# Turning and projecting inside a panel, with another order of VectorE's and ScalarE's work, in a graph layer

## The chip, the cores and the metric

One core of a Trainium2 chip. The metric is the device time of a run in microseconds; the kernel before has a median of 448.06 us in 3 runs.

## The reference

x is 4096 x 256, adj 4096 x 4096, all float32.

```python
h = jnp.maximum(_layernorm(x, axis=-1), 0.0)
rowsum = adj.sum(axis=1)
d_inv_sqrt = jnp.where(rowsum > 0, rowsum ** (-0.5), 0.0)
normalized_adj = d_inv_sqrt[:, None] * adj * d_inv_sqrt[None, :]
out = jax.nn.relu((normalized_adj @ h) @ W + b)
return x + out
```

## The kernel before

The kernel projects first (h W) and then multiplies by adj, whose transposed blocks come from memory in slots of 1 MB. The 32 blocks of 128 columns are taken in ten steps: steps 0 to 3 are narrow (2 blocks), steps 4 to 9 wide (4 blocks). In each step TensorE goes through 8 panels of 512 rows; a wide panel is 24 products of 128x128 by 128x512, as each of adj and G (the scaled h W) is held as a rounded part and a rest, and three of the four cross products are taken. ScalarE casts a slot to its rounded part `hi` and VectorE subtracts to get the rest `lo`, two slots ahead of TensorE. Meanwhile ScalarE sums the rows of adj for the next step (1 MB pieces `nat`), GpSimd makes the scales `s` of them and VectorE makes G. Panels 0 and 1 stay in PSUM; the other six share two pairs of banks with the turnings and projections, and VectorE gathers each panel into `acc` (gather). In steps 4 to 7 a chunk of x (512 rows) is normalised (take_stats, centre), turned by TensorE behind panel 4 and projected behind panel 6; the last step also turns the row factors d.

Of the kernel before, what the change touches and what calls it, by code (L numbers as in the profile page):

```python
# [20 lines left out]
BW = PW // P  # L21
# [12 lines left out]
HELD = 2  # L34


def panel_order(k):
    return list(range(HELD, NP)) + list(range(HELD)) if k == LAST else list(range(NP))

# [14 lines left out]

def nat_table():

    spread = {(2, 4): (2, 2, 0, 0), (2, 8): (3, 3, 2, 0), (4, 8): (2, 2, 1, 1, 1, 1, 0, 0)}
    table, m = [], 2 * WIDTHS[0]
    for k in range(LAST):
        for count in spread[WIDTHS[k], 2 * WIDTHS[k + 1]]:  # L60
            table.append(range(m, m + count))
            m += count
    return table + [range(0)] * (len(SLOTS) - len(table))


NATS = nat_table()


def slot_done(g):
# [15 lines left out]
def build(nc, x, x_t, adj, adj_t, w, b, out):  # L85
# [11 lines left out]
    with ExitStack() as ctx:  # L97
# [116 lines left out]


        uses = {}
        freed = []

        def use(key, signal, count):
            uses[key] = len(freed)  # L220
            freed.append((signal, count))

        for c in range(AHEAD):
            use(("turn", c), hT_ready, c + 1)
        gathered = 0
        for k in range(STEPS):
            for pos, i in enumerate(panel_order(k)):
                if i >= HELD:
                    gathered += 1
                    use(("panel", k, i), taken, gathered)  # L230
                if AHEAD <= k < NP and pos == 4:
                    use(("turn", k), hT_ready, k + 1)
                if AHEAD <= k < NP and pos == 6:
                    use(("project", k), hW_ready, k - RAW + 1)
                if k == LAST and pos % 2 == 0:
                    use(("d_row", pos // 2), d_row_ready, pos // 2 + 1)

        def pair_of(key):
            return moved[uses[key] % ROT]

        def chunk_product(c):
            return held[c % 2] if c < AHEAD else pair_of(("project", c))
# [6 lines left out]
        @block.sync  # L249
        def _(sp):  # L250
            def load_x(c):
                if c >= AHEAD:
                    sp.wait_ge(G_ready, G_count(BW * (c - 1) - 1))
                sp.dma_start(h(c), x[c]).then_inc(x_landed[c % AHEAD], DMA)

            def load_nat(m):
                at_least(sp, nat_summed, m - LN + 1)
                sp.dma_start(nat[m % LN][:, :], adj_rows[m // 2, m % 2]).then_inc(nat_landed[m % LN], DMA)

            def load_slot(g):  # L260
                if g in (2, 3):
                    sp.wait_ge(h_turned, 2 * (g - 1))
                at_least(sp, lo_ready, pieces(g - LA))
                sp.dma_start(at[g % LA][:, :, :], adj_t[g]).then_inc(at_landed[g % LA], DMA)

            load_x(0)
            load_x(1)
            sp.dma_start(w_sb[:, :, :], w.rearrange("(f p) n -> p f n", p=P)).then_inc(w_landed, DMA)
            load_x(2)
            load_x(3)  # L270
            for m in range(2 * WIDTHS[0]):
                load_nat(m)
            load_slot(0)
            load_slot(1)
            sp.dma_start(b_sb[:, :], b).then_inc(b_landed, DMA)
            order = panel_order(LAST)
            for g, (k, q, _) in enumerate(SLOTS):
                if k == LAST and q == 1:
                    sp.wait_ge(nat_summed, 2 * NB)
                    sp.wait_ge(G_ready, G_count(NB - 1))  # L280
                    for pos in range(LX):
                        sp.dma_start(x_out(pos), x_t[order[pos]]).then_inc(x_out_landed[pos], DMA)
                if q == 2 and AHEAD <= k < NP:
                    load_x(k)
                for m in NATS[g]:
                    load_nat(m)
                if g + 2 < len(SLOTS):
                    load_slot(g + 2)
            for pos in range(NP - 1):
                sp.wait_ge(out_ready, pos + 1)  # L290
                sp.dma_start(out[order[pos]], x_out(pos)).then_inc(stored[pos % LX], DMA)
                if pos + LX < NP:
                    sp.wait_ge(stored[pos % LX], DMA * (pos // LX + 1))
                    sp.dma_start(x_out(pos), x_t[order[pos + LX]]).then_inc(x_out_landed[pos % LX], DMA)
            for f in range(FD):
                sp.wait_ge(out_ready, NP + f)
                sp.dma_start(out[order[NP - 1], :, f, :],
                             x_out(NP - 1)[:, f, :]).then_inc(stored[(NP - 1) % LX], DMA)
            for e in range(LX):
                pieces_stored = len(range(e, NP, LX)) + (FD - 1 if e == (NP - 1) % LX else 0)  # L300
                sp.wait_ge(stored[e], DMA * pieces_stored)

        @block.scalar
        def _(act):
# [24 lines left out]
            def round_raw(c):  # L329

                act.wait_ge(hW_done, c + 1)
                nc.scalar.copy(G[:, BW * c:BW * (c + 1), 0, :],
                               held[c][:, :, :].rearrange("p a (t f) -> p (a t) f", f=D)).then_inc(raw_hi_made, 1)

            def take_product(c):
                act.wait_ge(hW_done, c + 1)
# [25 lines left out]
            take_product(3)  # L362
            round_slot(1)
            for g, (k, q, _) in enumerate(SLOTS):
                for m in NATS[g]:
                    sum_nat(m)
                if g + 2 < len(SLOTS):
                    round_slot(g + 2)
                if AHEAD <= k < NP and q == 5:
                    take_turned(k)  # L370
                if AHEAD <= k < NP and q == 7:
                    take_product(k)
                if k == LAST:
                    if q == 0:
                        act.wait_ge(b_landed, DMA)
# [9 lines left out]
        def _(pool):  # L385
# [67 lines left out]
            scale_of(0)  # L453
            rstd_of(1)
            scale_of(1)
            rstd_of(2)
            rstd_of(3)
            for k in range(LAST):
                first = FIRST[k + 1]
                for t in range(WIDTHS[k + 1]):  # L460
                    if AHEAD <= k < NP and t == 2:
                        mean_of(k)
                        rstd_of(k)
                    scale_of(first + t)
            for pos in range(NP):
                widen(pos)

        @block.vector
        def _(dve):
# [12 lines left out]
            def rest_of_raw(c):  # L482
                dve.wait_ge(raw_hi_made, c + 1)
                tiles = slice(BW * c, BW * (c + 1))
                nc.vector.tensor_tensor(out=G[:, tiles, 1, :],
                                        in0=held[c][:, :, :].rearrange("p a (t f) -> p (a t) f", f=D),
                                        in1=G[:, tiles, 0, :].bitcast(F32), op=ALU.subtract).then_inc(raw_ready, 1)

            def make_G(j):
# [79 lines left out]
                for c in range(2):  # L569
                    subtract(g, c)  # L570
            for g, (k, q, panels) in enumerate(SLOTS):
                n = len(panels)
                for m in NATS[g - 1] if g else ():
                    if m % 2 and m // 2 >= RAW * BW:
                        make_G(m // 2)
                if AHEAD <= k < NP and q == 3:
                    take_stats(k)
                if n == 1 and g + 2 < len(SLOTS):
                    subtract(g + 2)
                if AHEAD <= k < NP and q == 4:  # L580
                    centre(k)
                if k == LAST and q >= 1:
                    add_x(q - 1)
                for p in range(n):
                    gather(k, q * n + p)
                    if n == 2 and NARROW[SLOTS[g + 2][0]]:
                        subtract(g + 2, p)
                if n == 2 and not NARROW[SLOTS[g + 2][0]]:
                    subtract(g + 2)
                if k == LAST:  # L590
                    scale_rows(q)
            for f in range(FD):
# [2 lines left out]
        @block.tensor  # L595
        def _(pe):
            def pair_free(key):
                n = uses[key] - ROT
                if n >= 0:
                    signal, count = freed[n]  # L600
                    pe.wait_ge(signal, count)

            def turn(c):
# [9 lines left out]
            def project(c):  # L613
                half = BW // 2
                if c >= AHEAD:
                    pair_free(("project", c))
                elif c >= 2:
                    pe.wait_ge(raw_ready, c - 1)
                pe.wait_ge(hT_ready, c + 1)
                for a in range(2):  # L620
# [8 lines left out]
            def multiply(k, pos, i, g, p):  # L629
# [10 lines left out]
                for c, f in outer:  # L640
# [15 lines left out]
                    mm = nc.tensor.matmul(into[:, f, :], small, hi[g % RING][:, t, :], start=False, stop=ends)  # L656
                    if (k, pos) == (LAST, NP - 1) and c == WIDTHS[k] - 1:
                        mm.then_inc(half_done, 1)
                if (k, pos) != (LAST, NP - 1):
                    mm.then_inc(panel_done, 1)  # L660

            def turn_d(r):
                key = ("d_row", r)
                pair_free(key)
                for a in range(2):
                    pe.wait_ge(d_wide_ready, 2 * r + a + 1)
                    for t in range(BW):
                        mm = nc.tensor.transpose(pair_of(key)[:, a, t * P:(t + 1) * P], d_wide(2 * r + a, t),  # L668
                                                 ident[:, :])
                mm.then_inc(d_turned, 1)  # L670

            pe.wait_ge(consts_made, 1)
            turn(0)
# [8 lines left out]
            for g, (k, q, panels) in enumerate(SLOTS):  # L682
                for p, i in enumerate(panels):
                    pos = q * len(panels) + p
                    multiply(k, pos, i, g, p)
                    if AHEAD <= k < NP and pos == 4:
                        turn(k)
                    if AHEAD <= k < NP and pos == 6:
                        project(k)
                    if k == LAST and pos % 2 == 0:  # L690
                        turn_d(pos // 2)


# [24 lines left out]
```

## Time and profile before

| | |
|---|---|
| time, median of 3 | 448.06 us (446.04 to 470.11) |
| the profiled execution's own time | 448.08 us |
| its span | 446.2 us |
| TensorE busy | 402.6 us (90%) |
| VectorE busy | 279.8 us (63%) |
| ScalarE busy | 281.2 us (63%) |
| GpSimd busy | 138.8 us (31%) |
| DMA queue q1, share of 16 engines | 81.5% (147.07 MB) |
| mean granted TensorE clock | 0.969 |

The busy time of an engine is the sum over its instructions; a matmul's record overlaps the next one's, so TensorE's share says that it was seldom empty, not that it ran at its peak. The span is the time of one execution on the chip as the profiler saw it.

### The profile page before, as it was taken

What the parts mean: (1) busy time and instruction counts of PE and PEld (TensorE: products, weight loads), DVE (VectorE), ACT (ScalarE), POOL (GpSimd) and SP (SyncE); (2) the same over time, 40 slices, a digit from 0 to 9 for tenths busy, and PEclk for the clock granted to TensorE, in tenths of its full rate; (3) what the DMA queues carried; (4) which work ended last, traced back from release to release, by engine and by line L of the source; (5) the groups of instructions that cost most, each with busy time, mean ns of one, the idle gap of its engine ahead of it and who ended that gap; (6) DMA issues with size and microseconds to landing.
All of it is one profiled execution on the core that took longest, in us unless ns stands there. A gap on an engine that the chain in (4) does not pass through costs nothing.

```text
span 446.2 us, 4943 instructions
## 1 busy us (share of the span) xinstructions
PE 402.6 (90%) x1760; PEld 331.7 (74%) x1760; DVE 279.8 (63%) x279; ACT 281.2 (63%) x245; POOL 138.8 (31%) x303
## 2 busy tenths in 40 slices
PE   2998899999798839999699988999799999999995
PEld 2876688888587638888588866888578888877784
DVE  6354868685764764546663564646645567769974
ACT  2898686778777843878249681596715975355443
POOL 4377050503311350135301271021800424134450
PEclk9999899999999969999899996999979999999999
DMA  8999999999999994499927999089990999676543
GB/s 321 399 412 378 391 387 381 402 358 387 425 423 420 419 420 173 187 426 422 420 100 277 425 422 419 11 335 421 423 374 2 380 425 413 245 281 183 201 181 142
DMA packets 22472, 147.39 MB, mean 330 GB/s; under 512 B 2608, under 2 KB 2864, under 8 KB 6064
## 3 DMA queue, kind: packets, MB, share of 16 engines
q1 hardware_dynamic: 22448, 147.07, 81.5%
q8 instruction: 14, 0.23, 0.2%
q14 instruction: 10, 0.08, 0.0%
HBM read 142.87 MB, written 4.19 MB: 330 GB/s over the span
## 4 chain that ended last, share of the span: by engine, by line
PE 64%; DMA 10%; DVE 8%; ACT 6%; issue 6%; POOL 5%; SPq 0%; DVEq 0%; POOLq 0%; ACTq 0%
PE moved L654 14%; PE moved L655 14%; PE moved L656 14%; DMA at<-in_adj_t 5%; PE held L656 5%; PE held L654 5%; PE held L655 5%; DMA nat<-in_adj 5%; ACT nat L307 3%; PE moved L624 3%; PE moved L609 2%; DVE lo L512 2%; DVE stats L473 2%; DVE acc L527 1%; ACT hi L320 1%
## 5 line engine op out<-in xcount | busy, mean ns | idle before, releaser
L654 PE MATMUL moved<-hi,G 128*128 128x512 f32 x384 | 154.8, 403 | 11.7 <-DVE acc L527 7.1
L655 PE MATMUL moved<-lo,G 128*128 128x512 f32 x384 | 152.4, 397 | 0.0
L656 PE MATMUL moved<-hi,G 128*128 128x512 f32 x384 | 152.2, 396 | 0.0
L315 ACT CAST hi<-at 128x2048 fp32r<-128x2048 f32 x48 | 91.7, 1910 | 74.4 <-PE moved L656 62.5
L512 DVE TENSOR_TENSOR lo<-at,hi 128x2048 fp32r<-128x2048 f32 x48 | 109.9, 2291 | 44.6 <-ACT hi L315 44.5
L307 ACT ACTIVATE nat<-nat 128x2048 f32<-128x2048 f32 x64 | 122.3, 1914 | 20.3 <-DMA nat<-in_adj 20.1
L527 DVE TENSOR_TENSOR acc<-moved,acc 128x1024 f32<-128x1024 f32 x54 | 65.8, 1222 | 66.7 <-PE moved L656 66.6
L654 PEld LDWEIGHTS moved<-hi,G 128*128 128x128 f32 x384 | 74.3, 194 | 30.3 <-DVE acc L527 9.3
L656 PEld LDWEIGHTS moved<-hi,G 128*128 128x128 f32 x384 | 73.9, 192 | 15.8
L655 PEld LDWEIGHTS moved<-lo,G 128*128 128x128 f32 x384 | 73.9, 193 | 15.2
L424 POOL TENSOR_TENSOR row_sum<-part 128x1 f32<-128x1 f32 x32 | 7.7, 240 | 200.8 <-ACT nat L307 200.7
L508 DVE SCALAR_TENSOR_TENSOR lo<-at,s,hi 128x1024 fp32r<-128x1024 f32 x32 | 40.4, 1279 | 16.9 <-ACT hi L320 16.9
L654 PE MATMUL held<-hi,G 128*128 128x512 f32 x128 | 50.0, 390 | 0.9 <-DVE lo L508 0.9
L656 PE MATMUL held<-hi,G 128*128 128x512 f32 x128 | 49.8, 389 | 0.0
L655 PE MATMUL held<-lo,G 128*128 128x512 f32 x128 | 49.8, 389 | 0.0
L320 ACT ACTIVATE hi<-at,s 128x1024 fp32r<-128x1024 f32 x32 | 35.2, 1144 | 16.0 <-issue 14.0
L441 POOL TENSOR_SCALAR turned<-ident,d 128x128 f32<-128x128 f32 x32 | 26.0, 816 | 29.3 <-PE moved L668 27.0
L654 PEld LDWEIGHTS held<-hi,G 128*128 128x128 f32 x128 | 24.0, 188 | 6.1 <-issue 1.3
L656 PEld LDWEIGHTS held<-hi,G 128*128 128x128 f32 x128 | 24.0, 188 | 5.0
L655 PEld LDWEIGHTS held<-lo,G 128*128 128x128 f32 x128 | 24.0, 188 | 5.0
L609 PE MATMUL moved<-ident,turned 128*128 128x128 f32 x32 | 6.9, 387 | 18.2 <-DVE turned L479 18.2
L428 POOL TENSOR_TENSOR row_pow<-row_safe,minus_half 128x1 f32<-128x1 f32 x32 | 22.3, 698 | 2.7
(50 smaller groups left out, 275.8 us busy)
## 6 DMA issues: line engine op xcount, KB each, us to landing
nat<-in_adj SPq DMA_DIRECT2D x64, 1024.0 KB, 11.9
at<-in_adj_t SPq DMA_DIRECT2D x64, 1024.0 KB, 10.8
nat<-in_x_t SPq DMA_DIRECT2D x6, 512.0 KB, 3.6
out<-nat SPq DMA_DIRECT2D x5, 512.0 KB, 2.6
at<-in_x SPq DMA_DIRECT2D x4, 512.0 KB, 5.0
turned<-in_x SPq DMA_DIRECT2D x4, 512.0 KB, 8.5
turned<-in_x_t SPq DMA_DIRECT2D x2, 512.0 KB, 4.5
out<-turned SPq DMA_DIRECT2D x2, 512.0 KB, 2.9
```

The source lines that it names most:

```text
L307: nc.scalar.activation(nat[m % LN][:, :], nat[m % LN][:, :], ACT.Copy, accum_out=part[:, m // 2, m % 2:m % 2 + 1]).then_inc(nat_summed, 1)
L315: nc.scalar.copy(hi[g % RING][:, :, :], at[g % LA][:, :, :]).then_inc(hi_ready, 1)
L320: nc.scalar.activation(hi[g % RING][:, 2 * c:2 * c + 2, :], at[g % LA][:, 2 * c:2 * c + 2, :], ACT.Copy, scale=s[:, j:j + 1]).then_inc(hi_ ...
L428: then(nc.gpsimd.tensor_tensor(out=row_pow[:, one], in0=row_safe[:, one], in1=minus_half[:, 0:1], op=ALU.pow))
L441: wide = nc.gpsimd.tensor_scalar(d_wide(pos, t), ident[:, :], 0.0, d[:, j:j + 1], ALU.mult, ALU.add)
L508: nc.vector.scalar_tensor_tensor(out=lo[g % RING][:, tiles, :], in0=at[g % LA][:, tiles, :], scalar=s[:, j:j + 1], in1=hi[g % RING][:, til ...
L512: nc.vector.tensor_tensor(out=lo[g % RING][:, :, :], in0=at[g % LA][:, :, :], in1=hi[g % RING][:, :, :].bitcast(F32), op=ALU.subtract).the ...
L527: nc.vector.tensor_tensor(out=own, in0=pair[:, :, :], in1=own, op=ALU.add).then_inc(taken, 1)
L609: mm = nc.tensor.transpose(pair_of(key)[:, f, t * P:(t + 1) * P], h(c)[:, t, f * P:(f + 1) * P], ident[:, :])
L654: nc.tensor.matmul(into[:, f, :], big, hi[g % RING][:, t, :], start=begins, stop=False)
L655: nc.tensor.matmul(into[:, f, :], big, lo[g % RING][:, t, :], start=False, stop=False)
L656: mm = nc.tensor.matmul(into[:, f, :], small, hi[g % RING][:, t, :], start=False, stop=ends)
```

## The change

- TensorE's turning of chunk c moves from behind panel 4 into the middle of panel 5; the projection from behind panel 6 into the middle of panel 6; the last step's turnings of d from behind an even panel into its middle. Each uses the pair of banks that the panel around it does not use, and waits for that pair's last user.
- VectorE in wide steps: the subtraction for the slot after next comes first, then statistics and centring, then G; G of a tile is made up to two slots after its sums (before: one slot).
- ScalarE in wide steps: the cast of the slot comes ahead of the sums. The queue loads the slot ahead of the pieces to be summed. The projection is copied out in slot 6 (before: 7).
- The sums of a wide step are spread 1, 2, 1, 1, 1, 1, 1, 0 over its slots (before: 2, 2, 1, 1, 1, 1, 0, 0), those of step 3 2, 3, 3, 0 (before: 3, 3, 2, 0).
- GpSimd's rstd of chunks 2 and 3 comes behind the scales of steps 1 and 2.

```diff
@@ -34,6 +34,12 @@
 HELD = 2
 
 
+def chunk_of(k):
+
+    c = k
+    return c if AHEAD <= c < NP else None
+
+
 def panel_order(k):
     return list(range(HELD, NP)) + list(range(HELD)) if k == LAST else list(range(NP))
 
@@ -54,7 +60,7 @@
 
 def nat_table():
 
-    spread = {(2, 4): (2, 2, 0, 0), (2, 8): (3, 3, 2, 0), (4, 8): (2, 2, 1, 1, 1, 1, 0, 0)}
+    spread = {(2, 4): (2, 2, 0, 0), (2, 8): (2, 3, 3, 0), (4, 8): (1, 2, 1, 1, 1, 1, 1, 0)}
     table, m = [], 2 * WIDTHS[0]
     for k in range(LAST):
         for count in spread[WIDTHS[k], 2 * WIDTHS[k + 1]]:
@@ -64,6 +70,20 @@
 
 
 NATS = nat_table()
+
+
+def scale_slots():
+
+    table = {}
+    for g, (k, q, _) in enumerate(SLOTS):
+        for m in NATS[g]:
+            if m % 2 and m // 2 >= RAW * BW:
+                last = BASE[k + 1] - 1
+                table.setdefault(min(g + 2, last), []).append(m // 2)
+    return table
+
+
+MADE = scale_slots()
 
 
 def slot_done(g):
@@ -214,29 +234,30 @@
 
 
         uses = {}
-        freed = []
-
-        def use(key, signal, count):
-            uses[key] = len(freed)
-            freed.append((signal, count))
+        over = [None] * ROT
+
+        def use(key, pair, signal, count):
+            uses[key] = (pair, over[pair])
+            over[pair] = (signal, count)
 
         for c in range(AHEAD):
-            use(("turn", c), hT_ready, c + 1)
+            use(("turn", c), c % ROT, hT_ready, c + 1)
         gathered = 0
         for k in range(STEPS):
             for pos, i in enumerate(panel_order(k)):
                 if i >= HELD:
+                    use(("panel", k, i), gathered % ROT, taken, gathered + 1)
                     gathered += 1
-                    use(("panel", k, i), taken, gathered)
-                if AHEAD <= k < NP and pos == 4:
-                    use(("turn", k), hT_ready, k + 1)
-                if AHEAD <= k < NP and pos == 6:
-                    use(("project", k), hW_ready, k - RAW + 1)
+                c = chunk_of(k)
+                if c is not None and pos == 5:
+                    use(("turn", c), gathered % ROT, hT_ready, c + 1)
+                if c is not None and pos == 6:
+                    use(("project", c), gathered % ROT, hW_ready, c - RAW + 1)
                 if k == LAST and pos % 2 == 0:
-                    use(("d_row", pos // 2), d_row_ready, pos // 2 + 1)
+                    use(("d_row", pos // 2), gathered % ROT, d_row_ready, pos // 2 + 1)
 
         def pair_of(key):
-            return moved[uses[key] % ROT]
+            return moved[uses[key][0]]
 
         def chunk_product(c):
             return held[c % 2] if c < AHEAD else pair_of(("project", c))
@@ -280,11 +301,14 @@
                     sp.wait_ge(G_ready, G_count(NB - 1))
                     for pos in range(LX):
                         sp.dma_start(x_out(pos), x_t[order[pos]]).then_inc(x_out_landed[pos], DMA)
-                if q == 2 and AHEAD <= k < NP:
-                    load_x(k)
+                if q == 2 and chunk_of(k) is not None:
+                    load_x(chunk_of(k))
+                if not NARROW[k]:
+                    if g + 2 < len(SLOTS):
+                        load_slot(g + 2)
                 for m in NATS[g]:
                     load_nat(m)
-                if g + 2 < len(SLOTS):
+                if NARROW[k]:
                     load_slot(g + 2)
             for pos in range(NP - 1):
                 sp.wait_ge(out_ready, pos + 1)
@@ -362,14 +386,19 @@
             take_product(3)
             round_slot(1)
             for g, (k, q, _) in enumerate(SLOTS):
-                for m in NATS[g]:
-                    sum_nat(m)
+                c = chunk_of(k)
+                if NARROW[k]:
+                    for m in NATS[g]:
+                        sum_nat(m)
                 if g + 2 < len(SLOTS):
                     round_slot(g + 2)
-                if AHEAD <= k < NP and q == 5:
-                    take_turned(k)
-                if AHEAD <= k < NP and q == 7:
-                    take_product(k)
+                if c is not None and q == 5:
+                    take_turned(c)
+                if not NARROW[k]:
+                    for m in NATS[g]:
+                        sum_nat(m)
+                if c is not None and q == 6:
+                    take_product(c)
                 if k == LAST:
                     if q == 0:
                         act.wait_ge(b_landed, DMA)
@@ -453,15 +482,15 @@
             scale_of(0)
             rstd_of(1)
             scale_of(1)
-            rstd_of(2)
-            rstd_of(3)
             for k in range(LAST):
                 first = FIRST[k + 1]
                 for t in range(WIDTHS[k + 1]):
-                    if AHEAD <= k < NP and t == 2:
-                        mean_of(k)
-                        rstd_of(k)
+                    if t == 2 and chunk_of(k) is not None:
+                        mean_of(chunk_of(k))
+                        rstd_of(chunk_of(k))
                     scale_of(first + t)
+                if 2 <= k + 2 < AHEAD:
+                    rstd_of(k + 2)
             for pos in range(NP):
                 widen(pos)
 
@@ -569,24 +598,27 @@
                 for c in range(2):
                     subtract(g, c)
             for g, (k, q, panels) in enumerate(SLOTS):
-                n = len(panels)
-                for m in NATS[g - 1] if g else ():
-                    if m % 2 and m // 2 >= RAW * BW:
-                        make_G(m // 2)
-                if AHEAD <= k < NP and q == 3:
-                    take_stats(k)
-                if n == 1 and g + 2 < len(SLOTS):
+                c = chunk_of(k)
+                if NARROW[k] and NARROW[SLOTS[g + 2][0]]:
+                    for p in range(2):
+                        gather(k, 2 * q + p)
+                        subtract(g + 2, p)
+                elif NARROW[k]:
+                    for p in range(2):
+                        gather(k, 2 * q + p)
                     subtract(g + 2)
-                if AHEAD <= k < NP and q == 4:
-                    centre(k)
+                elif g + 2 < len(SLOTS):
+                    subtract(g + 2)
+                if c is not None and q == 3:
+                    take_stats(c)
+                if c is not None and q == 4:
+                    centre(c)
+                for j in MADE.get(g, ()):
+                    make_G(j)
                 if k == LAST and q >= 1:
                     add_x(q - 1)
-                for p in range(n):
-                    gather(k, q * n + p)
-                    if n == 2 and NARROW[SLOTS[g + 2][0]]:
-                        subtract(g + 2, p)
-                if n == 2 and not NARROW[SLOTS[g + 2][0]]:
-                    subtract(g + 2)
+                if not NARROW[k]:
+                    gather(k, q)
                 if k == LAST:
                     scale_rows(q)
             for f in range(FD):
@@ -595,9 +627,8 @@
         @block.tensor
         def _(pe):
             def pair_free(key):
-                n = uses[key] - ROT
-                if n >= 0:
-                    signal, count = freed[n]
+                if uses[key][1] is not None:
+                    signal, count = uses[key][1]
                     pe.wait_ge(signal, count)
 
             def turn(c):
@@ -656,6 +688,8 @@
                     mm = nc.tensor.matmul(into[:, f, :], small, hi[g % RING][:, t, :], start=False, stop=ends)
                     if (k, pos) == (LAST, NP - 1) and c == WIDTHS[k] - 1:
                         mm.then_inc(half_done, 1)
+                    if c == WIDTHS[k] // 2 - 1 and f == FD - 1:
+                        amid(k, pos)
                 if (k, pos) != (LAST, NP - 1):
                     mm.then_inc(panel_done, 1)
 
@@ -668,6 +702,15 @@
                         mm = nc.tensor.transpose(pair_of(key)[:, a, t * P:(t + 1) * P], d_wide(2 * r + a, t),
                                                  ident[:, :])
                 mm.then_inc(d_turned, 1)
+
+            def amid(k, pos):
+
+                if chunk_of(k) is not None and pos == 5:
+                    turn(chunk_of(k))
+                if chunk_of(k) is not None and pos == 6:
+                    project(chunk_of(k))
+                if k == LAST and pos % 2 == 0:
+                    turn_d(pos // 2)
 
             pe.wait_ge(consts_made, 1)
             turn(0)
@@ -683,12 +726,6 @@
                 for p, i in enumerate(panels):
                     pos = q * len(panels) + p
                     multiply(k, pos, i, g, p)
-                    if AHEAD <= k < NP and pos == 4:
-                        turn(k)
-                    if AHEAD <= k < NP and pos == 6:
-                        project(k)
-                    if k == LAST and pos % 2 == 0:
-                        turn_d(pos // 2)
 
 
 def kernel(**inputs):
```

## Rows read from the trace of the kernel before

**Rows 1.** Chain that ended last, 163 to 342 us: start us, us, what.

```profile
163.25 1.94 PE moved L609 x8
165.19 0.43 PE moved L654
...
176.54 3.45 PE moved L624 x16
180.22 0.23 PE moved L655
...
338.86 3.45 PE moved L624 x16
```

**Rows 2.** Waits of TensorE over the whole span: waited for, total us, times, longest.

```profile
PE moved L609 <- DVE turned L479: 18.2, 4, 7.3
...
PE moved L654 <- DVE acc L527: 7.1, 6, 2.4
```

**Rows 3.** A window of 20 us: length, busy us by engine, PEclk, DMA share, GB/s.

```profile
220.00:240.00 20.00, 20.00 (x89) 16.66 (x88) 8.77 (x7) 9.56 (x8) 1.26 (x5) 0.98 0.41 161
```

More of the change, by code:

```diff
@@ L332, in round_raw @@
                 nc.scalar.copy(G[:, BW * c:BW * (c + 1), 0, :],
-                               held[c][:, :, :].rearrange("p a (t f) -> p (a t) f", f=D)).then_inc(raw_hi_made, 1)
+                               held[c % 2][:, :, :].rearrange("p a (t f) -> p (a t) f", f=D)).then_inc(raw_hi_made, 1)
             def take_product(c):
@@ L485, in rest_of_raw @@
                 nc.vector.tensor_tensor(out=G[:, tiles, 1, :],
-                                        in0=held[c][:, :, :].rearrange("p a (t f) -> p (a t) f", f=D),
+                                        in0=held[c % 2][:, :, :].rearrange("p a (t f) -> p (a t) f", f=D),
                                         in1=G[:, tiles, 0, :].bitcast(F32), op=ALU.subtract).then_inc(raw_ready, 1)
```

## The prediction

> TensorE bounds the kernel where the change acts: a wide step is 8 panels of 24 products at 0.23 us, 44.2 us, plus a turning (1.94 us at half clock, so about 1.0 at the full one) and a projection (3.45 us), so 48.7 us. The chain puts the projections of steps 4 and 7 at 176.54 and 338.86 us: 162.3 us for three steps that need 146.1, so 16.2 us are lost [rows 1]. They lie at the turning: TensorE waits for the centring on VectorE, 18.2 us in 4 waits, the longest 7.3 us [rows 2]. Behind such a wait a product takes 0.43 us instead of 0.23 us, the level of 1.2 GHz [rows 1]. In step 4 that makes 7.3 us of wait and about 1.4 us of clock, 8.7 us. All four turnings: 25 us.
>
> The change puts the turning one and a half panels later (8 us, more than the longest wait), and lets the centring go ahead of G, which waited there for GpSimd's scale. The chain through statistics, scale, G, subtraction and centring then leaves the path that sets the end. Casts ahead of sums and the even spread bring slots earlier. The DMA has room behind the turnings (a share of 0.41 from 220 to 240 us), so a shorter span does not run into it [rows 3]. TensorE's own work stays the same. I give back 2 us for short new waits: a gathering must now end in mid panel, and the last step turns half a panel earlier. Sum: 448 - 25 + 2 = 425 us.
>
> The strongest way to the other side: each of 12 stops in mid panel (4 turnings, 4 projections, 4 of the last step) finds its pair of banks not yet gathered and waits as long as the longest such wait before, 2.4 us [rows 2], so 29 us come for the 25 that go: 452 us.
>
> I predict 425 us, 419 to 437 us; faster by over 2% 0.84, within 2% 0.11, slower 0.05.

## The result, and the profile after

| | before | after |
|---|---|---|
| time, median of 4 | 447.05 us | 421.93 us (420.80 to 424.12) |
| ratio, 95% interval | | 0.9453 (0.9395 to 0.9511) |
| span of the profiled run | 446.2 us | 419.7 us |
| TensorE busy | 402.6 us (90%) | 395.4 us (94%) |
| VectorE busy | 279.8 us | 279.4 us |
| ScalarE busy | 281.2 us | 279.1 us |
| DMA queue q1, share of 16 engines | 81.5% | 87.7% |

The kernel is 25.1 us faster (447.05 - 421.93). One run of before, of 470.11 us, was a slow one: it counts in the median and not in the ratio, and the means without it, 446.6 and 422.2 us, are 24.4 us apart. No engine has fewer instructions; what went is waiting, and half clock behind the waits. The waits of TensorE in the profile after (engine and line; the releaser; us in total, times, longest us):

```profile
PE moved L640 <- DVE at L508: 8.0, 1, 8.0
PE held L686 <- DVE G L525: 5.9, 2, 3.0
PE moved L686 <- DVE acc L553: 2.8, 1, 2.8
PE moved L702 <- DVE acc L556: 2.0, 1, 2.0
PE held L686 <- DVE lo L537: 0.9, 1, 0.9
```

The 18.2 us of waits for the centring [rows 2] are gone (the 8.0 us in the first row are the start of the kernel, alike in both, and the 2.8 us in the third are step 0, where before had 3.4 us), and so are the 7.1 us for gatherings, but for one of 2.0 us in the last step. A wait of 5.9 us for G has come, at the entry to step 4. It was not there before, and it has a part of the change behind it that the list of changes leaves out: in the narrow steps, too, VectorE now makes G behind gathering and subtraction, where it came first before. The chain that ended last, after (start us, us, what), answers to [rows 1]:

```profile
160.34 0.87 PE moved L640 x8
161.21 0.23 PE moved L686
...
166.68 3.45 PE moved L656 x16
...
208.24 0.88 PE moved L640 x8
209.11 0.23 PE moved L686
...
214.59 3.45 PE moved L656 x16
...
262.47 3.45 PE moved L656 x16
...
310.36 3.45 PE moved L656 x16
```

The turning takes 0.87 us and the products behind it 0.23 us each: TensorE keeps its full clock. The windows say the same (length, busy us by engine, the granted clock third from the end); the first is from before, the second from after:

```profile
260.00:280.00 20.00, 16.46 (x66) 13.40 (x65) 10.16 (x12) 8.54 (x8) 8.09 (x20) 0.83 0.97 402
160.00:340.00 180.00, 180.00 (x815) 150.03 (x814) 112.20 (x104) 121.32 (x98) 50.82 (x119) 1.00 0.88 355
```

The projections of steps 4 to 7 are 47.91, 47.88 and 47.89 us apart, 143.7 us in all (310.36 - 166.68), where before they were 162.3 us apart. In the window from 220 to 240 us the profile after has a DMA share of 0.74, where [rows 3] had 0.41:

```profile
220.00:240.00 20.00, 20.00 (x90) 16.57 (x89) 10.79 (x8) 13.98 (x11) 1.79 (x6) 1.00 0.74 280
```

The starts of the projections divide the span into three stretches. In kernels with the projection in mid panel it comes 12 products (2.7 us at 0.227 us) earlier in the work, so for these 2.7 us are added to the first stretch and taken from the last.

| stretch of the profiled run | before | after | gained |
|---|---|---|---|
| start to the projection of step 4 | 176.5 us | 169.4 us | 7.1 us |
| projection of step 4 to that of step 7 | 162.3 us | 143.7 us | 18.6 us |
| projection of step 7 to the end | 107.3 us | 106.6 us | 0.7 us |

### The profile page after: what moved, and what is told of

It reads as the page before. It is cut to its first block, busy times and chain, and to the rows that moved or that the text cites. A ratio compares the mean times of both kernels' runs of the same rounds, so it can differ in the third digit from the quotient of the medians.

```text
span 419.7 us, 4943 instructions
## 1 busy us (share of the span) xinstructions
PE 395.4 (94%) x1760; PEld 327.1 (78%) x1760; DVE 279.4 (67%) x279; ACT 279.1 (66%) x245; POOL 136.3 (32%) x303
## 3 DMA queue, kind: packets, MB, share of 16 engines
q1 hardware_dynamic: 22448, 147.07, 87.7%
## 4 chain that ended last, share of the span: by engine, by line
PE 77%; DMA 9%; ACT 6%; DVE 4%; issue 4%; SPq 0%; POOL 0%; DVEq 0%; ACTq 0%; POOLq 0%
PE moved L686 17%; PE moved L688 17%; PE moved L687 17%; DMA at<-in_adj_t 6%; PE held L686 6%; PE held L687 6%; PE held L688 6%; PE moved L656 3%; ACT nat L331 2%; PE moved L640 2%; DMA nat<-in_adj 2%; ACT hi L339 1%; PE held L656 1%; DVE acc L556 1%; DMA at<-in_x 1%
## 5 line engine op out<-in xcount | busy, mean ns | idle before, releaser
L686 PE MATMUL moved<-hi,G 128*128 128x512 f32 x384 | 151.7, 395 | 2.9 <-DVE acc L553 2.8
L688 PE MATMUL moved<-hi,G 128*128 128x512 f32 x384 | 150.2, 391 | 0.0
L687 PE MATMUL moved<-lo,G 128*128 128x512 f32 x384 | 150.0, 391 | 0.0
L686 PEld LDWEIGHTS moved<-hi,G 128*128 128x128 f32 x384 | 72.4, 189 | 18.6 <-DVE acc L553 3.7
L688 PEld LDWEIGHTS moved<-hi,G 128*128 128x128 f32 x384 | 72.4, 189 | 15.3
L687 PEld LDWEIGHTS moved<-lo,G 128*128 128x128 f32 x384 | 72.5, 189 | 14.7
L453 POOL TENSOR_TENSOR row_sum<-part 128x1 f32<-128x1 f32 x32 | 10.5, 329 | 210.0 <-ACT nat L331 210.0
L686 PE MATMUL held<-hi,G 128*128 128x512 f32 x128 | 51.6, 403 | 6.8 <-DVE G L525 5.9
L688 PE MATMUL held<-hi,G 128*128 128x512 f32 x128 | 51.0, 399 | 0.0
L537 DVE SCALAR_TENSOR_TENSOR lo<-at,s,hi 128x1024 fp32r<-128x1024 f32 x32 | 40.3, 1279 | 12.4 <-ACT hi L344 12.4
L686 PEld LDWEIGHTS held<-hi,G 128*128 128x128 f32 x128 | 24.7, 193 | 13.4 <-DVE G L525 3.7
L470 POOL TENSOR_SCALAR turned<-ident,d 128x128 f32<-128x128 f32 x32 | 28.5, 893 | 16.4 <-PE moved L702 14.0
L688 PEld LDWEIGHTS held<-hi,G 128*128 128x128 f32 x128 | 24.8, 194 | 5.4
L457 POOL TENSOR_TENSOR row_pow<-row_safe,minus_half 128x1 f32<-128x1 f32 x32 | 20.9, 653 | 2.7
L371 ACT ACTIVATE acc<-acc,b_sb 128x512 f32<-128x512 f32 x16 | 11.0, 719 | 14.8 <-DVE acc L571 14.8
```

The lines of the kernel that those rows point to most:

```text
L457: then(nc.gpsimd.tensor_tensor(out=row_pow[:, one], in0=row_safe[:, one], in1=minus_half[:, 0:1], op=ALU.pow))
L470: wide = nc.gpsimd.tensor_scalar(d_wide(pos, t), ident[:, :], 0.0, d[:, j:j + 1], ALU.mult, ALU.add)
L537: nc.vector.scalar_tensor_tensor(out=lo[g % RING][:, tiles, :], in0=at[g % LA][:, tiles, :], scalar=s[:, j:j + 1], in1=hi[g % RING][:, til ...
L686: nc.tensor.matmul(into[:, f, :], big, hi[g % RING][:, t, :], start=begins, stop=False)
L687: nc.tensor.matmul(into[:, f, :], big, lo[g % RING][:, t, :], start=False, stop=False)
```

## What held the centring before

The chain of before around the turning of step 5 (start us, us, what):

```profile
202.94 1.41 DVE stats L473 x4
204.42 2.37 POOL mean L401
...
208.90 1.04 POOL rstd L418
...
211.70 0.20 POOL s L432
...
212.00 0.37 DVE G L494
...
212.79 1.91 DVE lo L512
...
215.00 1.15 DVE turned L479 x4
216.28 1.07 PE moved L609 x8
```

VectorE's own row for this G, with its wait in brackets:

```profile
212.00 0.36 DVE L494 TENSOR_SCALAR G<-turned,s 128x256 fp32r<-128x256 f32 x1 [3.53 <-POOL s L432]
```

It reads as a loop through two queues. GpSimd makes the mean by 207.1 us, so the centring's inputs were there then. But GpSimd goes on to rstd and then to the scale `s` of the next tile (211.9 us). VectorE has G of that tile ahead of the subtraction and the centring, waits for `s`, and comes to the centring at 215.0 us. Over the four steps VectorE's waits of this kind were 3.8, 3.5, 3.4 and 3.7 us, 14.4 us together; TensorE's waits at the turnings were 7.3, 3.6, 3.5 and 3.8 us.

The Trainium skill, "PSUM — Partial Sum Buffer", Engine vs sequencer instructions, says that the queues of ScalarE, VectorE and GpSimd are strictly first in, first out. By that rule, the trace agrees: VectorE has nothing in hand for 3.5 us ahead of 212.00 us, though all that the centring needs was there, and from 209.4 us on also the cast that the subtraction ahead of it needs.

The order of VectorE after, in the same step (start us, us, engine, line, operation, what):

```profile
202.11 2.30 DVE L541 TENSOR_TENSOR lo<-at,hi 128x2048 fp32r<-128x2048 f32 x1
204.33 1.13 DVE L508 TENSOR_SCALAR turned<-turned,minus_mean 128x256 f32<-128x256 f32 x4
205.38 0.34 DVE L523 TENSOR_SCALAR G<-turned,s 128x256 fp32r<-128x256 f32 x1
205.76 0.48 DVE L525 SCALAR_TENSOR_TENSOR G<-turned,s,G 128x256 fp32r<-128x256 f32 x1
206.16 1.22 DVE L556 TENSOR_TENSOR acc<-moved,acc 128x1024 f32<-128x1024 f32 x1
```

Centring, G and gathering follow each other without a gap, and the gathering ends at 207.4 us, 0.9 us ahead of the turning at 208.24 us.

## The experiments

Each ran beside the kernel before. The first four shared one chip (before there 446.38 us), the last two another (before there 447.57 us).

### The places alone

The kernel before, with turning, projection and turnings of d in mid panel:

```diff
+                    if c == WIDTHS[k] // 2 - 1 and f == FD - 1:
+                        amid(k, pos)
...
-                if AHEAD <= k < NP and q == 7:
+                if AHEAD <= k < NP and q == 6:
                     take_product(k)
```

> The kernel before with only the places changed (turning in mid panel 5, projection in mid panel 6, the last step's turnings of d in mid panel, and the copy of the projection in slot 6). Theory, that the order of VectorE's work made the gain: the centring still comes behind a G that waits for GpSimd's scale (14.4 us in four such waits in the trace of before), and a turning in mid panel 5 must also wait for the gathering of panel 4, which stands behind the centring, so it wins only the half panel, 2.7 us, less the gathering's 1.2 us at each of 4 turnings: about 6 us, 438 to 444 us. Rival, that the place made the gain: the turning comes 8 us later than before and the waits of 3.5 to 7.3 us are gone: at most 428 us.

Measured: 436.75 us, ratio 0.9771 (0.9707 to 0.9836). Waits of TensorE:

```profile
PE moved L608 <- DVE acc L527: 14.1, 4, 5.5
...
PE moved L653 <- DVE acc L527: 4.7, 3, 2.3
```

The waits at the turnings are still there, 14.1 us instead of 18.2 us, now for the gathering that VectorE does behind the centring. The turning comes half a panel later than before, 12 products or 2.7 us; the 8 us of the second expectation, as of the forecast, misread the change. The place alone did not make the gain. It gained 9.6 us all the same, more than the 2 to 8 us expected. Of the 12.4 us by which the profiled span fell, 7.8 us lie in steps 5 to 7 (154.5 us for 162.3 us), 1.6 us ahead of them, and 3.0 us behind the projection of step 7, which I had not priced.

### The order alone

The kernel after, with all places put back:

```diff
-                    if c == WIDTHS[k] // 2 - 1 and f == FD - 1:
-                        amid(k, pos)
...
+                    if chunk_of(k) is not None and pos == 4:
+                        turn(chunk_of(k))
+                    if chunk_of(k) is not None and pos == 6:
+                        project(chunk_of(k))
+                    if k == LAST and pos % 2 == 0:
+                        turn_d(pos // 2)
```

> The kernel after with only the places put back (turning behind panel 4, projection behind panel 6, turnings of d behind the panel, copy of the projection in slot 7); order and spread are those of after. Theory, that order made the gain: in the trace of after the centring of step 4 ends at 157.6 us, as panel 4 does, so a turning behind panel 4 waits hardly at all: 421 to 428 us. Rival, that the place made it: the waits at the turnings come back, 438 us or more.

Measured: 434.10 us, ratio 0.9683 (0.9609 to 0.9756). Waits of TensorE:

```profile
PE moved L687 <- DVE acc L556: 9.0, 8, 4.0
PE moved L641 <- DVE at L508: 8.1, 1, 8.1
PE held L687 <- DVE G L525: 6.2, 2, 3.9
```

At the turnings the theory holds: no wait for the centring is left, and the three steps take 147.6 us (320.16 - 172.52), 14.7 us less than before. The time is outside both expectations, because the stretch behind the projection of step 7 takes 113.3 us, 6.0 us more than before. The chain of this kernel in the last step:

```profile
372.55 0.33 SPq L303
...
373.87 9.11 DMA at<-in_adj_t
...
383.01 1.92 ACT hi L339
...
387.16 1.22 DVE nat L577
388.38 1.15 DVE acc L556
...
394.25 1.15 DVE acc L556
```

The loads of x for the output (L303) wait for the last G; they are issued at 372.55 us, and the slot behind them in the same queue (373.87 us) lands at 383 us. ScalarE waited 3.0 us for it, and VectorE then does the subtraction, the addition of x and the gathering of each panel in a row. Behind the turning of d at 390.4 us the next panel takes the pair of banks of the panel just ended, so TensorE waits 4.0 us, until 395.4 us, for the gathering that starts at 394.25 us. It takes both for this wait: the late VectorE and the old place, which puts the next panel on that pair. In before, with the old place and VectorE in time, the longest such wait there is 0.9 us. From 390 to 400 us TensorE is busy 5.97 us of 10 at a granted clock of 0.74, so the wait also costs half clock. In before the same loads were issued at 382.55 us, 8.8 us ahead of the gathering that closes the step before the last (391.3 us); here they come as that gathering starts (372.6 us). No run moved these loads alone, so that they cost the time is read from the chain and not tested.

### G behind the centring, alone

```diff
+                made = [m // 2 for m in (NATS[g - 1] if g else ()) if m % 2 and m // 2 >= RAW * BW]
+                if n == 2:
+                    for j in made:
+                        make_G(j)
...
                 if AHEAD <= k < NP and q == 4:
                     centre(k)
+                if n == 1:
+                    for j in made:
+                        make_G(j)
```

> The kernel before with one thing changed: in wide steps VectorE makes G behind the subtraction and the centring of its slot, not ahead of them. Theory, that the centring waited behind a G that waited for GpSimd's scale: the waits of TensorE at the turnings fall from 18.2 us to 4 to 6 us (what is left is in step 4, where the cast of the slot ends late) and the low clock behind three of them goes, 428 to 434 us. Rival, that the centring is late for another reason (statistics, sums or casts): the waits at the turnings stay above 12 us, 440 to 448 us.

Measured: 437.03 us, ratio 0.9786 (0.9717 to 0.9855). Waits of TensorE:

```profile
PE moved L658 <- DVE acc L527: 14.5, 10, 2.4
...
PE moved L613 <- DVE turned L479: 5.3, 4, 3.6
```

The waits at the turnings fell to 5.3 us, 3.6 us of it in step 4, as the theory said, so the G that stood ahead did hold the centring. The time fell by 9.3 us and not by 12 to 18: G now waits ahead of the gathering, and TensorE's waits for gatherings rose from 7.1 us in 6 [rows 2] to 14.5 us in 10. A good part of the wait had moved one item down the same queue. In the kernel after, which makes G up to two slots behind its sums, no gathering of steps 4 to 7 is waited for; that delay of G was not tried by itself.

### The sums of step 3 as before

```diff
-(2, 8): (2, 3, 3, 0)
+(2, 8): (3, 3, 2, 0)
```

> The kernel after with the sums of step 3 spread 3, 3, 2, 0 as before. In the trace of after TensorE waits 5.9 us for G at the entry to step 4 and is then at half clock for a dozen products. Theory, that the DMA, at a share of 1.0 from 100 to 155 us, bounds this stretch whatever the order: the wait moves elsewhere and the time stays, 420 to 424 us. Rival, that the later sums of step 3 cost this wait: it goes and the time falls to 413 to 417 us.

Measured: 422.79 us, ratio 0.9437 (0.9377 to 0.9496): the time of after. The wait for G was 4.7 us instead of 5.9 us, and a wait of 2.6 us for a gathering stood beside it; the turning of step 4 came at 160.09 us, where after has 160.34 us. The DMA share from 100 to 160 us stayed at 0.99 to 1.01. So that spread neither costs nor brings anything that shows. That the DMA sets the wait is not shown by this: it is as full in before, where TensorE has no wait for G there. All kernels with the new order have the wait (4.7 to 6.2 us) and none with the old one does, the one with G behind the centring in wide steps alone included. That points to the later place of G in step 3, which was not put back by itself.

### The turnings of d behind their panels

The kernel after with the last step's turnings of d and their pairs of banks as before:

```diff
+        moves = 0
...
+                    use(("d_row", pos // 2), moves % ROT, d_row_ready, pos // 2 + 1)
+                    moves += 1
...
-                if k == LAST and pos % 2 == 0:
-                    turn_d(pos // 2)
...
                     multiply(k, pos, i, g, p)
+                    if k == LAST and pos % 2 == 0:
+                        turn_d(pos // 2)
```

> The kernel after with only the last step's turnings of d put back behind their panels, with the pair of banks they took before; turnings and projections of steps 4 to 7 stay in mid panel. With order changed and all places put back the profiled span was 13.8 us longer than after, and by the times of the step-7 projections 6.7 us of that lay behind it. Theory, that these 6.7 us are the turnings of d (the panel behind one writes into the pair of the panel just ended and waits for its gathering): the steps up to the last stay as in after and the time is 426 to 430 us. Rival, that they come from the projections' place or from the late G alone: 421 to 424 us.

Measured: 425.91 us, ratio 0.9538 (0.9450 to 0.9626). Its waits of TensorE from 350 us on:

```profile
PE moved L689 <- DVE acc L559: 4.7, 3, 3.4
```

The steps up to the last are as in after (projections of steps 4 and 7 at 165.67 and 309.35 us, 143.7 us apart). Behind the last projection this kernel takes 113.9 us and after 109.3 us: 4.6 us, less than the 6.7 us expected. Two other kernels with these turnings in mid panel, those with the sums of step 3 and of the wide steps as before, take 110.8 and 109.1 us there. The interval of the ratio overlaps that of after, so the timed runs alone don't separate the two; the trace shows where the time of this one profiled run lies.

### The sums of the wide steps as before

```diff
-(4, 8): (1, 2, 1, 1, 1, 1, 1, 0)
+(4, 8): (2, 2, 1, 1, 1, 1, 0, 0)
```

> The kernel after with only the spread of the wide steps' sums put back to 2, 2, 1, 1, 1, 1, 0, 0. Theory, that it is the order on VectorE (subtraction and centring ahead of G, and G up to two slots behind its sums) that frees the turning: no wait at the turnings, 420 to 424 us. Rival, that the spread over seven slots is what takes the late G and the casts out of the way: waits of 2 us and more at each of 4 turnings with the low clock behind them, 428 us or more.

Measured: 423.81 us, ratio 0.9494 (0.9435 to 0.9553). The three steps take 146.6 us (313.11 - 166.52), 2.9 us more than after. Waits of TensorE:

```profile
PE moved L640 <- DVE acc L556: 2.4, 2, 1.3
```

A turning waits for the gathering at two of four places, the longest time 1.3 us. The spread over seven slots is a small part of the gain, and by the times alone (overlapping intervals) it is not told from none.

## Why the prediction was right

The forecast was 425 us (419 to 437) and faster; measured were 421.93 us. The gain forecast was 23 us, the measured one 25.1 us. The wait that the forecast named did go, and for one of the two reasons that it gave; the other rested on a misreading of the change.

**Main cause.** In steps 4 to 7 of the kernel before, TensorE waited at the turning (the transposes of a chunk of x) for VectorE's centring of that chunk, 18.2 us in four waits, and VectorE was late because G stood ahead of the centring in its queue and waited 14.4 us for GpSimd's scale; behind the waits TensorE ran at half clock. With all of the new order of work and the old places of turnings and projections no such wait was left, and the three steps from the projection of step 4 to that of step 7 took 147.6 us instead of 162.3 us. With only G put behind the centring in the kernel before, the waits for the centring fell to 5.3 us, but the kernel took 437.0 us: G then stood ahead of VectorE's gathering of the panel, and TensorE's waits for gatherings rose from 7.1 to 14.5 us. Which other part of the new order (the subtraction first, G two slots behind its sums, casts ahead of sums) keeps the gatherings in time was not tried part by part. The new places take the rest of these steps (147.6 us to 143.7 us) and what the order costs in the last step.

**Neither half makes the gain by itself.** On one chip, beside 446.4 us of before, the places alone took 436.8 us and the order alone 434.1 us. The two gains, 9.6 and 12.3 us, sum to 21.9 us, and both together gave 25.1 us beside other runs of before. In the profiled spans it is 12.4 and 12.7 us against 26.5 us. So the two about add up; a surplus of 1.4 to 3.2 us is no more than the runs of one kernel differ by (3.3 to 4.1 us).

**The bound and the size.** The forecast put a wide step at 48.7 us of TensorE's work: 24 products of 0.23 us in each of 8 panels, a turning and a projection. The steps now take 47.9 us each, as a product comes every 0.227 us and the turning takes 0.87 us. So steps 5 to 7 gave 18.6 us where 16.2 us were forecast. The stretch to the projection of step 4 gave 7.1 us where 8.7 us were forecast: the wait at its turning went, but TensorE comes to the end of panel 4 of that step at 157.6 us (160.34 - 2.7), where before it was there at 156.0 us (163.25 - 7.3). A new wait for G of 5.9 us, with half clock behind it, stands there in place of 6.0 us of other waits. The sum of both, 25.7 us, is close to the 25 us of the forecast, partly as the two errors are opposite.

**"One and a half panels later (8 us), more than the longest wait" was the step that failed.** The turning stood behind panel 4 and now stands in the middle of panel 5. That is half a panel, 12 products or 2.7 us, and less than each of the four waits (3.5 to 7.3 us). With the new places alone, in the old order, the turnings still waited 14.1 us in four waits, up to 5.5 us. A turning in mid panel takes the pair of banks of the panel before and must wait for its gathering, which stands behind the centring in VectorE's queue. Only with the new order is that gathering in time. That the total came out close in spite of this is owed to the order, which took the waits away by itself.

**"Casts ahead of sums and the even spread bring slots earlier" is not shown.** At the entry to step 4 TensorE waits 5.9 us for G in the kernel after and then does a dozen products at 0.43 us; before, it did not wait for G there. With the sums of step 3 spread as before the kernel took 422.8 us, the same, and the wait was 4.7 us. The wait is in each kernel with the new order and in none with the old one, which points to VectorE's making G later in step 3; that was not tested by itself. With the sums of the wide steps spread as before it took 423.8 us, and the three steps 2.9 us more. The casts' place by itself was not tried.

**The 2 us given back for new waits came out otherwise.** The forecast charged them to gatherings that must end in mid panel and to the earlier turnings of d, the row factors. The kernel after has one such wait, 2.0 us, at the second turning of d: the slot of adj that is queued behind the loads of x for the output lands late, ScalarE waits 5.3 us for it, and VectorE then gathers late (engine rows of after, the wait in brackets):

```profile
375.47 1.91 ACT L339 CAST hi<-at 128x2048 fp32r<-128x2048 f32 x1 [5.26 <-DMA at<-in_adj_t]
382.03 1.09 PE L702 MATMUL moved<-ident,turned 128*128 128x128 f32 x8 [2.00 <-DVE acc L556]
```

The new place of these turnings saves time even so: with them alone put back behind their panels the stretch behind the last projection was 4.6 us longer. There the panel behind a turning takes the pair of the panel just ended and waits for its gathering. The order costs time there: with the new order and the old places that stretch took 6.0 us more than before, while with the new places alone it took 3.0 us less. With both it took 0.7 us less. The traces show what comes with the new order: the last G is made about 9 us later against the work, and with it come the loads of x that wait for it and the slot behind them in the queue. That this is the whole cost was not tested.

**The way to the other side,** 12 stops in mid panel with a wait of 2.4 us each (452 us), did not happen: the one wait of 2.0 us is all there is.

**Half clock.** Behind the waits at the turnings of before a product took 0.43 us, the level of 1.2 GHz, until the clock rose; after the turnings now, to which TensorE comes without an idle gap, it takes 0.23 us. The Trainium skill, "TensorE: Matmul & The Clock Gate", What's actually happening, says that the throttled state is the default and that activity releases it. By that rule, the trace agrees: the granted clock from 260 to 280 us, a stretch with one of the waits, was 0.83 before, when TensorE was busy 16.5 of the 20 us, and is 1.00 after, when it was busy all the time.

## What to carry to other kernels

When the bound engine waits for a helper, look in that helper's queue for what stands ahead of the awaited item and what that waits for; then move the blocked item so far back that its input is surely there, not just behind the one consumer, or the wait moves to the next (with G just behind the centring, TensorE waited 5.3 us at the turnings instead of 18.2 us, but 14.5 us for gatherings instead of 7.1 us). Moving the consumer later helps only as far as every other thing it needs, here a free pair of banks, is also ready; and count the distance in the code, as half a panel was taken for one and a half here. A side use of rotating banks cost less here on the pair that the panel around it does not use than between two panels. A later last item of a stage can delay loads that wait for it, and everything queued behind them, as the last G seems to here: read the stage behind the one that is mended.

## What the runs showed of the hardware

Small operations of GpSimd took as long as VectorE's subtraction beside them. In before, the sum of the means of step 5 (4 elements a partition) took 2.36 us while the subtraction ran, and the operation behind it 0.24 us:

```profile
204.42 2.36 POOL L401 TENSOR_TENSOR mean<-stats 128x4 f32<-128x4 f32 x1 [8.99 <-DVE stats L473]
204.43 2.29 DVE L512 TENSOR_TENSOR lo<-at,hi 128x2048 fp32r<-128x2048 f32 x1
206.87 0.24 POOL L403 TENSOR_SCALAR minus_mean<-mean 128x4 f32<-128x4 f32 x1
213.03 2.61 POOL L428 TENSOR_TENSOR row_pow<-row_safe,minus_half 128x1 f32<-128x1 f32 x1
```

The first two began together and ended within 0.1 us of each other. The last row began inside the next subtraction (212.79 to 215.07 us) and ended 0.57 us behind it; 0.57 us is also the median of this operation, so it looks as if it had waited for the subtraction's end. The Trainium skill, "SBUF — State Buffer", Summary: rules for kernel authors, says that when VectorE has two SBUF inputs while the GpSimd operation reads SBUF, the second to issue is blocked until the first finishes. By that rule, the trace agrees in the last row; in the first two the starts are 0.01 us apart, so which was second can't be told. Spans on GpSimd are rough, and the overlap was not tested by itself.
